# A recurrent attention block on eight cores: the engines' instruction order written out in three parts

## What was changed

The one slot loop of every engine (and of JOBS) is replaced by three parts: calls written out one by one for the first steps, a loop over 16 slots with an order of its own, and calls written out one by one for the last steps. The calls, their operands and their waits are the same; `first_weights_*` and `causal_*` now stand only in the written-out parts. Job ("Q", n, 0) moves from bank 2 to bank 3. Of the diff, 1,059 lines long, the core:

```diff
@@ -55,8 +55,6 @@
 CAUSAL = STEPS - 1
-DRAIN = 6
-SLOTS = range(-4, STEPS + DRAIN)
...
-BANK = {"Q": (2, 1,),
+BANK = {"Q": (3, 1,),
...
-JOBS = []
-for s in SLOTS:
-    JOBS += [("A_MIX", s - 2, 0),
-             ("SPREAD", s - 4, 0),
-             ("PT", s - 3, 0),
-             ("PT", s - 3, 1),
...
-             ("Q", s - 1, 1),
-             ("K", s - 1, 0),
-             ("K", s - 1, 1),
-             ("VAR", s - 3, 0)]
-JOBS = [job for job in JOBS if (causal if job[0].startswith("A_") else valid)(job[1])]
+JOBS = [
+    ("K", 0, 1), ("Q", 0, 1), ("Q", 0, 0), ("K", 0, 0), ("V", 0, 0), ("V", 0, 1), ("Q", 1, 0), ("K", 1, 0),
...
+    ("Q", 3, 1), ("K", 3, 0), ("K", 3, 1)]
+for s in range(5, 21):
+    JOBS += [
+        ("SPREAD", s - 4, 0), ("PT", s - 3, 0), ("PT", s - 3, 1), ("GATE", s - 4, 0), ("VALUE", s - 4, 0),
+        ("U", s - 3, 0), ("U", s - 3, 1), ("OUT", s - 4, 0), ("V", s - 2, 0), ("ATTN", s - 3, 0), ("V", s - 2, 1),
+        ("MEAN", s - 3, 0), ("Q", s - 1, 0), ("Q", s - 1, 1), ("K", s - 1, 0), ("K", s - 1, 1), ("VAR", s - 3, 0)]
+JOBS += [
...
+    ("MEAN", 23, 0), ("A_SCORES", 26, 0), ("VAR", 23, 0), ("A_MIX", 25, 0), ("SPREAD", 23, 0),
+    ("GATE", 23, 0), ("VALUE", 23, 0), ("A_PT", 26, 0), ("A_OUT", 24, 0), ("A_MIX", 26, 0), ("A_OUT", 25, 0),
+    ("OUT", 23, 0), ("A_OUT", 26, 0)]
...
@@ scalar
-            for s in SLOTS:
+            first_weights_high(0, 1)
+            warm_exp(0)
+            square(0, 0)
+            input_high(1)
+            input_high(2)
+            first_weights_high(0, 2)
+            first_weights_high(0, 3)
+            input_high(3)
+            square(0, 1)
+            warm_exp(1)
+            square(0, 2)
+            square(0, 3)
+            square(1, 0)
+            square(1, 1)
+            square(1, 2)
+            square(1, 3)
...
+            for s in range(5, 21):
                 square(s, 1)
                 queries(s - 1, 0)
+                centred_squares(s - 3)
                 queries(s - 1, 1)
-                centred_squares(s - 3)
                 square(s, 2)
                 keys(s - 1, 0)
-                causal_mixed(s - 1)
                 square(s, 3)
                 keys(s - 1, 1)
-                causal_exp(s)
+                probabilities_out(s - 2, 0)
+                probabilities_out(s - 2, 1)
                 next_weights_high(s)
-                probabilities_out(s - 2, 0)
-                first_weights_high(s + 1, 1)
-                probabilities_out(s - 2, 1)
                 gelu(s - 3, 0)
                 gelu(s - 3, 1)
                 gelu(s - 3, 2)
                 warm_exp(s + 1)
                 values_out(s - 2, 0)
                 values_out(s - 2, 1)
+                exponentials(s - 1)
                 input_high(s + 1)
-                first_weights_high(s + 1, 2)
-                exponentials(s - 1)
                 values_copy(s - 1, 0)
-                causal_pT(s)
                 square(s + 1, 0)
-                causal_qkv(s + 1)
                 values_copy(s - 1, 1)
-                first_weights_high(s + 1, 3)
+
+            square(21, 1)
+            queries(20, 0)
+            centred_squares(18)
+            queries(20, 1)
+            square(21, 2)
+            keys(20, 0)
+            square(21, 3)
...
+            values_out(23, 0)
+            values_out(23, 1)
+            causal_pT(25)
+            causal_qkv(26)
+            centred_squares(23)
+            causal_mixed(25)
+            causal_exp(26)
+            gelu(23, 0)
+            gelu(23, 1)
+            gelu(23, 2)
+            causal_pT(26)
+            causal_mixed(26)
...
@@ vector
-            for s in SLOTS:
+            input_low(1)
+            input_low(2)
+            rope(0, 0)
+            rope(0, 1)
+            rope(0, 2)
+            rope(0, 3)
+            sums_of_squares(0)
+            norms(0, 0)
+            norms(0, 1)
+            norms(0, 2)
+            norms(0, 3)
+            norms(0, 4)
+            norms(0, 5)
+            norms(0, 6)
+            norms(0, 7)
+            norms(0, 8)
+            rope(1, 0)
+            rope(1, 1)
+            input_low(3)
+            rope(1, 2)
...
+            for s in range(3, 19):
                 norms(s + 1, 1)
-                causal_normalise(s + 1)
                 norms(s + 1, 2)
-                layer_output(s - 2)
                 norms(s + 1, 3)
                 norms(s + 1, 4)
-                input_low(s + 2)
+                layer_output(s - 2)
                 norms(s + 1, 5)
                 norms(s + 1, 6)
                 norms(s + 1, 7)
+                input_low(s + 2)
                 norms(s + 1, 8)
                 sums(s)
                 residual(s - 1)
+                reciprocals(s)
                 rope(s + 2, 0)
-                reciprocals(s)
                 centre(s - 1)
-                causal_add(s - 1)
                 rope(s + 2, 1)
-                causal_max(s + 2)
                 rope(s + 2, 2)
                 variances(s - 1)
-                causal_bias(s + 2)
                 rope(s + 2, 3)
                 standardise(s - 1)
                 affine(s - 1)
                 sums_of_squares(s + 2)
                 maxima(s + 1)
-                causal_reciprocal(s + 2)
+                norms(s + 2, 0)
                 gated_values(s - 1, 0)
                 gated_values(s - 1, 1)
                 gated_values(s - 1, 2)
                 subtract(s + 1)
-                norms(s + 2, 0)
+
+            norms(20, 1)
+            norms(20, 2)
+            norms(20, 3)
+            norms(20, 4)
+            norms(20, 5)
+            layer_output(17)
+            norms(20, 6)
...
@@ tensor
-            for s in SLOTS:
+            project(0, 0)
+            project(0, 1)
+            project(0, 2)
+            project(0, 3)
+            project(1, 0)
+            project(1, 1)
+            project(1, 2)
+            project(1, 3)
+            transpose_qk(0, 1, 1)
+            transpose_qk(0, 0, 1)
+            transpose_qk(0, 0, 0)
+            transpose_qk(0, 1, 0)
+            scores_open(0)
+            scores(0, 0)
+            scores(0, 1)
+            scores(0, 2)
+            scores(0, 3)
+            project(2, 0)
+            values_in(0, 0)
+            project(2, 1)
+            values_in(0, 1)
+            project(2, 2)
+            scores_open(1)
+            transpose_qk(1, 0, 0)
+            project(2, 3)
+            transpose_qk(1, 1, 0)
+            transpose_qk(1, 0, 1)
+            transpose_qk(1, 1, 1)
...
+            for s in range(5, 21):
                 scores_open(s - 2)
-                causal_mix(s - 2)
                 scores(s - 2, 0)
                 scores(s - 2, 1)
                 spread(s - 4)
                 transpose_p(s - 3, 0)
                 transpose_p(s - 3, 1)
                 scores(s - 2, 2)
+                scores(s - 2, 3)
                 hidden(s - 4, "GATE")
-                scores(s - 2, 3)
                 hidden(s - 4, "VALUE")
                 values(s - 3, 0)
                 values(s - 3, 1)
                 values(s - 3, 2)
                 values(s - 3, 3)
-                causal_out(s - 3)
                 ffn_out(s - 4)
                 values_in(s - 2, 0)
                 attend(s - 3, 0)
                 attend(s - 3, 1)
-                causal_transpose(s - 1)
                 project(s, 0)
-                causal_project(s)
                 values_in(s - 2, 1)
                 project(s, 1)
                 mean(s - 3)
-                causal_scores(s)
                 transpose_qk(s - 1, 0, 0)
                 transpose_qk(s - 1, 0, 1)
                 project(s, 2)
@@ -1353,6 +1973,178 @@
                 project(s, 3)
                 transpose_qk(s - 1, 1, 1)
                 variance(s - 3)
+
+            scores_open(19)
+            scores(19, 0)
+            scores(19, 1)
+            spread(17)
+            transpose_p(18, 0)
...
+            causal_project(26)
+            mean(23)
+            causal_scores(26)
+            variance(23)
+            causal_mix(25)
+            spread(23)
+            hidden(23, "GATE")
+            hidden(23, "VALUE")
+            causal_transpose(26)
+            causal_out(24)
+            causal_mix(26)
+            causal_out(25)
+            ffn_out(23)
+            causal_out(26)
```

More of the change, by code:

```diff
@@ L532, in _ @@
             split_low(0, 0)
-            for s in SLOTS:
-                first_weights_low(s, 1)
+            table(0)
+            table(1)
+            first_weights_low(0, 1)
+            first_weights_low(0, 2)
+            first_weights_low(0, 3)
+            table(2)
+            table(3)
+            join(0, 0)
+            join(0, 1)
+            normalise(0, 0)
+            normalise(0, 1)
+            join(1, 0)
+            next_weights_low(0)
+            join(1, 1)
+            normalise(1, 0)
+            normalise(1, 1)
+            probabilities(0)
+            join(2, 0)
+            join(2, 1)
```

(445 more changed lines are left out.)

259 lines of the change are left out of this document (242 added, 17 removed), and 13 rows, old and new, of the table JOBS.

## The computation

```python
x = L0_attn_x                                  # (8, 512, 128)
xn = _layernorm(x)
s = causal_attention(xn, qkv_w, out_w, out_b)  # one head, 512 x 512 scores
y = xn
for i in range(6):                             # DEPTH
    # 16 heads of 64, windows of 32 tokens that look back on the window before
    y = attn_layer(shift_tokens(y), Wqkv[i], q_scale[i], k_scale[i], Wo[i]) + y
    #   q, k: l2norm, scale, rotary; softmax over 64 keys; @ Wo
    y = ffn_layer(shift_tokens(y), ln_g[i], ln_b[i], W1[i], b1[i], W2[i], b2[i]) + y
    #   layernorm, a * gelu(gate), 341 hidden
return x + s * silu(y)
```

## The kernel as it stood

| | before |
|---|---|
| median of 3 timed executions | 463.02 us |
| all three | 459.8, 463.02, 497.72 us |
| the profiled execution's own time | 460.68 us |
| span of its slowest core (core 4), from first to last instruction | 457.8 us |
| spans of its eight cores | 451.4 to 457.8 us |
| mean granted TensorE clock, cores 0 to 7 | 0.976 to 0.992 |

### Its profile

One profiled execution on the slowest core, in us unless ns is written; L12 is line 12 of the kernel. 1 busy time (PEld: TensorE's weight loads), 2 busy tenths in 40 slices (PEclk: granted clock), 3 DMA queues, 4 the chain that ended last, 5 costly groups with the idle time before them and its releaser, 6 DMA issues.

```text
span 457.8 us, 19449 instructions; the slowest of 8 cores (451.4 to 457.8 us)
## 1 busy us (share of the span) xinstructions
PE 416.9 (91%) x8230; PEld 350.9 (77%) x8230; DVE 380.0 (83%) x763; ACT 334.1 (73%) x607; POOL 321.1 (70%) x204
## 2 busy tenths in 40 slices
PE   4465999999998998999999999999999999999873
PEld 4254788878887887878887888888888888888662
DVE  3578999998999678998998999899999999895434
ACT  2444688787788477887887887788887778776754
POOL 4787797797688386797796797698779758553200
PEclk9998999999999599999999999999999999999998
DMA  7832234334226223134224225224323212202200
GB/s 164 185 86 71 55 102 129 78 91 117 77 59 135 62 70 106 50 95 119 77 79 118 72 63 139 72 61 120 99 56 95 52 47 61 72 9 67 70 1 24
DMA packets 32325, 37.81 MB, mean 83 GB/s; under 512 B 5232, under 2 KB 23024, under 8 KB 32240
## 3 DMA queue, kind: packets, MB, share of 16 engines
q1 hardware_dynamic: 32240, 36.58, 30.9%
HBM read 18.21 MB, written 0.26 MB: 40 GB/s over the span
## 4 chain that ended last, share of the span: by engine, by line
PE 84%; issue 5%; DVE 3%; ACT 3%; DMA 2%; SPq 1%; POOL 1%; ACTq 0%; POOLq 0%
PE ring L1074 43%; PE pj L1074 16%; PE sc L1074 10%; PE ring L1107 10%; PE ring L1147 5%; DMA v<-wqkv_dram 2%; PE ring L1223 1%; DVE norm_v L817 1%; SPq L333 1%; DVE t L805 1%; POOL pn L510 0%; ACT sq L570 0%; ACT L759 0%; ACT L698 0%; ACT L626 0%
## 5 line engine op out<-in xcount | busy, mean ns | idle before, releaser
L500 POOL TENSOR_TENSOR t<-t,norm_r 128x1024 f32<-128x1024 f32 x48 | 90.5, 1906 | 83.9 <-DVE norm_r L788 83.9
L805 DVE TENSOR_TENSOR t<-pj,rot 128x1024 f32<-128x1024 f32 x96 | 117.0, 1221 | 19.3 <-ACT sq L570 18.3
L490 POOL TENSOR_TENSOR t<-t 128x1024 f32<-128x1024 f32 x48 | 112.7, 2370 | 4.0 <-DVE t L805 4.0
L570 ACT ACTIVATE sq<-pj 128x512 f32<-128x512 f32 x96 | 57.3, 598 | 32.4 <-PE pj L1074 30.3
L1074 PE MATMUL pj<-w_hi,xs_hi 128*128 128x512 f32 x96 | 46.3, 482 | 15.5 <-DVE xs_lo L947 11.5
L1074 PE MATMUL ring<-pT,v 64*64 64x32 f32 x2304 | 53.2, 223 | 4.8 <-issue 4.8
L1074 PEld LDWEIGHTS ring<-pT,v 64*64 64x64 f32 x2304 | 49.7, 138 | 9.0 <-issue 8.6
L1107 PE MATMUL ring<-eye,t 128*128 128x128 f32 x384 | 55.3, 278 | 0.0
L817 DVE TENSOR_REDUCE norm_v<-sq 128x32 f32<-128x2048 f32 x24 | 54.6, 2275 | 0.0
L510 POOL TENSOR_TENSOR pn<-e,den 128x1024 f32<-128x1024 f32 x24 | 45.7, 1906 | 12.2 <-DVE den L881 12.2
L1107 PEld LDWEIGHTS ring<-eye,t 128*128 128x128 f32 x384 | 44.8, 142 | 10.3 <-POOL t L500 6.0
(11 more groups left out here) (120 smaller groups left out, 903.7 us busy)
## 6 DMA issues: line engine op xcount, KB each, us to landing
v<-v_sb SPq DMA_DIRECT2D x96, 128.0 KB, 2.4
wst<-wqkv_dram SPq DMA_DIRECT2D x66, 128.0 KB, 2.6
v<-v_sb SPq DMA_DIRECT2D x84, 64.0 KB, 2.0
wo_sb<-wo_dram SPq DMA_DIRECT2D x24, 128.0 KB, 2.8
wf_sb<-wf_dram SPq DMA_DIRECT2D x18, 134.5 KB, 2.6
wf_sb<-wf_dram SPq DMA_DIRECT2D x6, 134.0 KB, 2.5
qsc_sb<-qsc_dram SPq DMA_DIRECT2D x6, 128.0 KB, 4.2
v<-wqkv_dram SPq DMA_DIRECT2D x6, 128.0 KB, 3.9
```

The source lines that it names most:

```text
L490: nc.gpsimd.tensor_tensor(v, v, turned, ALU.add).then_inc(joined.sem, 1)
L500: nc.gpsimd.tensor_tensor(v, v, norm_r[:, n % NORMS, g * H:g * H + H].unsqueeze(2).to_broadcast([P, H, D]), ALU.mult).then_inc(normed.sem, 1)
L570: nc.scalar.activation(sq[:, c // 2, h:h + 512], pj[c % 2][:], ACT.Square).then_inc(squared.sem, 1)
L805: nc.vector.tensor_tensor(t12[:, n % 2:3:2 - n % 2, g, h:h + 512].rearrange("p k (h d) -> p k h d", h=heads), bank[:].rearrange("p (h d) - ...
```

## Forecast, written ahead of the run

The prediction took TensorE to bound the kernel and summed 460.7 - 4 (start) - 3 (end) - 0.5 (steady slots) = 453.2 us. It expected 453.0 us, between 445.5 and 461.0.

## Timing with the edit

Change in run time: +2.7%.

| | before | after |
|---|---|---|
| median of 5 timed executions each | 464.05 us | 473.85 us |
| ratio after / before, 95% interval | | 1.0268 (1.0214 to 1.0321) |
| the profiled execution's own time | 460.68 us | 473.85 us |
| span of its slowest core | 457.8 us | 472.1 us |
| spans of its eight cores | 451.4 to 457.8 us | 468.0 to 472.1 us |

The account below looks back on a forecast made before the run.

Parts of the forecast that it names:

- The middle: The 16 steady slots: the work itself stays the same, so the new order wins little, 0.5 us.
- The strongest way to the other side: In each of 16 steady slots the written-out order makes an engine wait before ready work: 0.6 us each, about 463 us.
- Filling: Kernel start, 20 to 40 us: computing xs_lo of steps 1 and 2 ahead wins about VectorE's idle time, 4 us.
- Draining: Last 18 us: running causal tiles earlier, with one causal matmul left behind the last ffn_out, wins 3 us.

## Looking back

### Why the prediction was wrong

The prediction said 453.0 us, 445.5 to 461.0, and the kernel took 473.85 us, 2.7% more than before. Point by point:

**The middle: wrong, and this is the step that failed.** It said that in the steady slots the work itself is the same, so that the new order can win little there, and gave it a gain of 0.5 us, with a chance of 0.06 that the kernel would be slower by over 2%. It took the duration of every instruction as fixed and looked at gaps only. The main cause of the outcome is one duration that the order changed: VectorE's lower bound on the sums of squares, a tensor_scalar on 128x32 that takes 0.17 us, took 1.78 us in 14 of the 16 steady slots of the slowest core. The change moved it from behind the softmax's subtraction to a place ahead of the gated values. In the new order it begins 0.06 to 0.09 us after GpSimd has begun its 1.8 us split of the next weights, and it ends 0.04 us after that split does. The gated values stand behind it, so TensorE waited 12.9 us for them in 14 waits that the kernel before did not have. Shown by two runs: the same kernel with that call alone put behind subtract took 458.28 us (0.9976 of before), and with the call left in its new place but written as a one-source reduce, which leaves out the bound of 1e-24, it took 454.42 us (0.9896 of before), although in 10 of the 16 slots it still began behind the split.

Where the time went, by the starts of the 128x2048 reduce of the squares in the timelines (medians of the eight cores, us):

| stretch | before | changed | call behind the subtraction | call as a reduce |
|---|---|---|---|---|
| start to the reduce of step 0 | 22.7 | 23.4 | 22.9 | 22.8 |
| step 0 to step 4 (filling) | 59.3 | 57.5 | 57.2 | 56.9 |
| step 4 to step 20 (16 steady slots) | 263.8 | 282.5 | 263.9 | 263.4 |
| step 20 to step 23 | 49.7 | 52.4 | 51.7 | 52.1 |
| step 23 to the end | 56.4 | 53.8 | 53.9 | 53.8 |

The steady slots lost 18.7 us, 1.2 us a slot, and either form of the repair gives all of it back. The loss of the whole kernel is smaller (2.7%), as its time is that of the slowest core: before, that was core 4, with a granted clock of 0.91 between 140 and 200 us and 270.6 us in the steady slots, against 283.7 in the changed kernel. 14 waits of 1.6 us would be 22 us; TensorE's 14 waits add up to 12.9.

**Why the two meet in slot after slot.** Both engines set out from the same event, the end of VectorE's inverse root (norm_r). With the call moved ahead alone, in the kernel before, GpSimd worked from there without a pause and began the split after 11.58 us, and VectorE came to the call after 11.55 us; in the changed kernel it was 11.66 and 11.73 us (medians of the steady slots of the profiled core). Two chains of nearly equal length repeat in every slot, and 0.1 us decides the race. With the call moved ahead alone, it was first by 0.02 to 0.05 us in most slots, stayed at 0.17 us, and the kernel took 462.05 us (1.005 of before). With VectorE's whole steady order in the kernel before, in which the reciprocals stand ahead of the first rope, the split was first in all 16 slots and the kernel took 489.34 us (1.063). The changed kernel with the reciprocals put back took 464.30 us (1.009), with five long calls left. So the loss needs both moves, the call's and for the most part the reciprocals'; what the later places of layer_output and input_low add was not tried apart.

**The strongest way to the other side: near in kind, wrong in place and size.** It was that the written-out order makes an engine wait in front of ready work in each slot, at 0.6 us a slot, which would give 463 us and no gain. It was 1.2 us a slot, and it was not an engine waiting in its queue, but an instruction waiting inside its duration; with the measured 18.7 us in place of 9.6 this way would have given about 472 us. The natural suspects for such a wait, the new orders of TensorE and ScalarE, are cleared: with those two put back and VectorE's order kept, the kernel took 483.48 us, 1.054 of before where the change as a whole has 1.027.

**Filling: the wait went as said, the gain did not come.** The prediction counted 4 us. The wait of TensorE for the low part of the input fell from 11.5 to 0.8 us, and TensorE's busy time between 20 and 40 us rose from 10.3 to 14.4 us. But from the first reduce of the squares to that of step 4 the eight cores took 57.5 us instead of 59.3 (medians), a gain of 1.8. The first two steps came 4.2 us closer together (27.1 us, then 22.9) and the next two 2.7 us further apart (31.9, then 34.6). The prediction had said that VectorE's own work would become the limit, and so it did: TensorE's wait for the rotary products rose from 2.6 to 8.0 us. What was mis-sized is the gain, taken from VectorE's idle time in the one stretch of 20 us; between 40 and 60 us TensorE's busy time fell from 18.1 to 17.3 us and between 60 and 80 us from 20.0 to 19.6. Without the long call the filling was much the same, 57.2 and 56.9 us.

**Draining: the end is shorter as said, but nothing was won.** The prediction counted 3 us, for causal tiles that run earlier and leave less behind the last steps. From the last reduce of the squares to the end the cores took 53.8 us instead of 56.4. In the chain of waits of the changed kernel the last Gelu is followed by the output matmuls and, 2.9 us after it began, by Silu's table load; before, a causal copy and its matmuls lay between and it was 4.9 us (446.2 to 451.2). But the last three distances between the steps, from step 20 to step 23, took 52.4 us instead of 49.7. Both together are 106.2 us, where they were 106.1. Without the long call they are 105.5 us, so the written-out end is worth about 0.6 us. The prediction looked at the last 18 us only and put the price of running the causal tiles earlier at nothing; which of the moved calls costs the time between steps 20 and 23 was not tried.

**The rule behind the wait.** The Trainium skill's page "SBUF — State Buffer", section "SBUF: two separate sides", says that VectorE and GpSimd share one pair of SBUF ports as an exclusive lock: a VectorE instruction in a two-port mode, or with two SBUF inputs against a GpSimd instruction that reads SBUF, and a GpSimd instruction shut each other out for the whole instruction, and the one that starts first has it. The traces agree for VectorE: 1.78 us behind the split, 0.17 us ahead of it. That GpSimd is held in its turn does not show here: the split took 1.80 to 1.85 us whichever of the two began first. The Trainium skill's page "VectorE: DVE Perf Modes" (section "Mode 2×_2P — use both read ports for one tensor") counts an fp32 tensor_scalar with source and result in SBUF among the two-port instructions; the run with the reduce agrees, as the same 32 columns then went through beside the split in 0.17 us. No trace shows in which mode an instruction ran.

### What to carry to other kernels

Before moving a short VectorE call, look at what GpSimd does at the new place: here a 0.17 us tensor_scalar took as long as was left of GpSimd's 1.8 us instruction. Keep such calls where GpSimd is idle, or write them in a form that doesn't wait. A group whose count is the same and whose busy time or median has grown is the first thing to look for after a reordering; the table of waits names only who stood behind it. If the two engines come due within a tenth of a microsecond of each other in every slot, moving anything ahead of either can decide the race for the whole loop. And a gain at one end of a pipeline is to be counted over all the slots that were rewritten: here the stretch behind the last step's reduce became 2.6 us shorter and the three slots ahead of it 2.7 us longer.

### What was not expected of the hardware

The wait of the call on VectorE does not show as idle time or as a wait of that engine. It is counted as busy time of the instruction: VectorE's share rose from 83% to 86% while it ran the same 763 instructions.

A tensor_tensor with two sources in SBUF takes longer in the same way. In the filling of the changed kernel, which moved the low parts of steps 1 and 2 forward, VectorE's two calls beside GpSimd's splits (VectorE's timeline, then GpSimd's):

```profile
10.59 0.29 DVE L1250 TENSOR_TENSOR xs_lo<-xs,xs_hi 128x128 fp32r<-128x128 f32 x1 [0.38 <-ACT xs_hi L781]
...
13.45 3.22 DVE L1250 TENSOR_TENSOR xs_lo<-xs,xs_hi 128x128 fp32r<-128x128 f32 x2 [0.61 <-ACT xs_hi L781]
```

```profile
8.94 1.80 POOL L522 TENSOR_TENSOR w_lo<-wst,w_hi 128x768 fp32r<-128x768 f32 x1
...
12.88 1.81 POOL L522 TENSOR_TENSOR w_lo<-wst,w_hi 128x768 fp32r<-128x768 f32 x1
14.65 3.70 POOL L522 TENSOR_TENSOR w_lo<-v,w_hi 128x768 fp32r<-128x768 f32 x2
```

The first, which begins in the last 0.15 us of another split, takes its usual 0.29 us; the two behind the splits took 3.22 us together, the second 1.91 (14.76 to 16.67, in the chain of waits). The mean of this group rose from 292 to 465 ns. The second call stands in the chain of waits, so it may be part of why the filling brought so little, by an estimate up to 1.6 us (1.91 less 0.29); it was not tried apart.

Reduces of one source (2.27 and 1.21 us) ran beside GpSimd's adds, and ropes, which read PSUM and SBUF (1.22 us), beside its other instructions, in every slot with their times unchanged.
